# Stored parts loaded two to a transfer, and one product for the last blocks of value and gate

### What does this kernel compute?

```python
xn = _layernorm(x)                                  # x: 1 x 4096 x 256
x = x + attention(xn) + ffn(xn)

# attention: h = 16 heads, d = 16, n = 4096
qkv = einsum('bnk,ok->bno', xn, (sigmoid(mask) > 0.5) * qkv_weight)
attn = softmax(einsum('bhid,bhjd->bhij', q, k) * 256 ** -0.5)
out = einsum('bhij,bhjd->bhid', attn, v)            # then out projection and bias

# ffn: 2 layers; HID = 682
q, k, v = split(shift_token(x) @ wqkv)              # l2norm, scales, rotary xpos
x = x + local_attention(q, k, v) @ wo               # window 128 and the one before it
h = layernorm(shift_token(x)) * lg + lb
a, g = split(h @ w1 + b1, 2)                        # w1: 256 x 1364, a and g: 682 each
x = x + (a * gelu(g)) @ w2 + b2
```

### What does the change do?

The four 16-row copies in `k_max` are parts 0, 1, 0, 1: one DMA now brings parts 0 and 1 together (32 rows). The copies in `q_max` are parts 0, 0, 1, 1: one DMA now brings one part twice, by a broadcast source. In the queue's order, `q_max` of group 0 comes before the first keys, `q_max` of group 1 after the last of group 0's keys, and at the end of the first phase the rows of maxima come ahead of the second half of group 1's keys. In the feed-forward part the weights `w1` get 22 columns of zeros between the value half and the gate half, and the last 42 gate columns are moved right behind them: one product of 106 output rows gives the last value block in rows 0 to 41 and the last gate block in rows 64 to 105. The gate step of the last pair then holds one block. ScalarE reads the gate block from rows 64 to 105, with a bias of its own at those rows, and its Gelu writes it to rows 0 to 41. `w1` is loaded by three DMAs in place of one.

```diff
--- before.py
+++ after.py
@@ -60,6 +60,8 @@
 HID = int(D * 4 * 2 / 3)
 MT = (HID + P - 1) // P
 MLAST = HID - (MT - 1) * P
+GATE_ROW = 64
+GATES = HID + GATE_ROW
 ST = 2 * WIN
 PAIRS = LH // 2
 MASKED = -1e30
@@ -337,7 +339,8 @@
 
         wqkv = sb("wqkv", [P, 2, 3 * INNER])
         wo = sb("wo", [P, PAIRS, D])
-        w1 = sb("w1", [P, 2, 2 * HID])
+        w1 = sb("w1", [P, 2, 2 * HID + GATE_ROW - MLAST])
+        b1_last = sb("b1_last", [P, L, 2, MT])
         w2 = sb("w2", [P, MT, D])
         ln_gb = sb("ln_gb", [P, L, 2, 2])
         b1 = sb("b1", [P, L, 2, MT])
@@ -422,7 +425,7 @@
         v_link, v_lng, v_gate, v_xn, v_norm, v_rest, a_p2, v_p3 = (
             sem(x) for x in ("v_link", "v_lng", "v_gate", "v_xn", "v_norm", "v_rest", "a_p2", "v_p3"))
         t_xT, a_xn, a_xnT, t_tile, t_v, a_p1, a_vt = (sem(x) for x in ("t_xT", "a_xn", "a_xnT", "t_tile", "t_v", "a_p1", "a_vt"))
-        g_xs, g_set = sem("g_xs"), sem("g_set")
+        g_xs, g_set, g_pad, d_last = sem("g_xs"), sem("g_set"), sem("g_pad"), sem("d_last")
 
         t_mx, v_mx, v_minus, t_mT, v_mp = (sem(x) for x in ("t_mx", "v_mx", "v_minus", "t_mT", "v_mp"))
         t_s, a_exp, t_pv, v_acc, t_ot, v_den, v_o = (
@@ -490,20 +493,23 @@
                 sp.dma_start(dst, a[name].partition_broadcast(P)).then_inc(d_bias, 16)
             sp.dma_start(ln_gb[:], a["ln_gb"]).then_inc(d_small, 16)
             sp.dma_start(b1[:], a["b1"]).then_inc(d_small, 16)
+            sp.dma_start(b1_last[GATE_ROW:GATE_ROW + MLAST], a["b1"][0:MLAST]).then_inc(d_last, 16)
 
             def load_k_max(hg, hp, chunks, done):
                 cols = slice(chunks.start * CQ, chunks.stop * CQ)
                 for rg in range(2):
-                    for r, part in enumerate(K_MAX):
-                        at, row = 64 * rg + HD * r, (hg * HG + hp + 2 * rg) * HD
-                        sp.dma_start(k_max[at:at + HD, hp, cols], k_parts[part, row:row + HD, cols]).then_inc(done, 16)
+                    row = (hg * HG + hp + 2 * rg) * HD
+                    for at in range(64 * rg, 64 * rg + MROWS, 2 * HD):
+                        sp.dma_start(k_max[at:at + 2 * HD, hp, cols], k_parts[0:2, row:row + HD, cols]).then_inc(done, 16)
 
             def load_q_max(hg):
                 for hp in range(2):
                     for rg in range(2):
-                        for r, part in enumerate(Q_MAX):
-                            at, row = 64 * rg + HD * r, (hg * HG + hp + 2 * rg) * HD
-                            sp.dma_start(q_max[at:at + HD, hg % 2, hp, :], q_parts[part, row:row + HD, :]).then_inc(d_qm[hg % 2], 16)
+                        row = (hg * HG + hp + 2 * rg) * HD
+                        for part in range(2):
+                            at = 64 * rg + 2 * HD * part
+                            twice = q_parts[part:part + 1, row:row + HD, :].to_broadcast([2, HD, CQ])
+                            sp.dma_start(q_max[at:at + 2 * HD, hg % 2, hp, :], twice).then_inc(d_qm[hg % 2], 16)
 
             def load_q(hg):
                 rows = slice(hg * HG * HD, (hg + 1) * HG * HD)
@@ -538,14 +544,14 @@
                 if c == NC // 2:
                     for b in range(SPARE):
                         sp.wait_ge(d_parts[b], 16 * stored(split_of[c, False, 0], b))
+                    load_q_max(0)
                     for hp in range(2):
                         load_k_max(0, hp, range(0, NC // 2), d_km_half[0])
-                    load_q_max(0)
-                    load_q_max(1)
             for b in range(SPARE):
                 sp.wait_ge(d_parts[b], 16 * stored(len(SPLITS), b))
             for hp in range(2):
                 load_k_max(0, hp, range(NC // 2, NC), d_km_half[1])
+            load_q_max(1)
             sp.wait_ge(t_xT, NC)
             load_q(0)
             load_q(1)
@@ -556,11 +562,11 @@
                 load_values(k)
             for k in range(RING):
                 load_keys(k)
-            for hp in range(2):
-                sp.wait_ge(t_mx, MAXP * (3 + hp) // 4)
-                load_k_max(1, hp, range(NC), d_km[hp])
+            sp.wait_ge(t_mx, MAXP * 3 // 4)
+            load_k_max(1, 0, range(NC), d_km[0])
             sp.wait_ge(v_mp, 4)
             load_max_rows(0)
+            load_k_max(1, 1, range(NC), d_km[1])
 
             for hg in range(NHG):
                 if 1 <= hg < NHG - 1:
@@ -597,6 +603,8 @@
         @block.gpsimd
         def _(pool):
             g = nc.gpsimd
+            g.memset(w1[:, :, HID:HID + GATE_ROW - MLAST], 0.0).then_inc(g_pad, 1)
+            pool.wait_ge(g_pad, 1)
             g.memset(v_stage[:], 1.0).then_inc(g_set, 1)
             pool.wait_ge(g_set, 1)
             g.memset(kT[:], 0.0).then_inc(g_set, 1)
@@ -615,7 +623,10 @@
                 g.dma_start(wo[:], a["wo"][l]).then_inc(d_wo, 16)
 
             def load_w1(l):
-                g.dma_start(w1[:], a["w1"][l]).then_inc(d_w1, 16)
+                last = HID - MLAST
+                g.dma_start(w1[:, :, 0:HID], a["w1"][l, :, :, 0:HID]).then_inc(d_w1, 16)
+                g.dma_start(w1[:, :, GATES - MLAST:GATES], a["w1"][l, :, :, HID + last:2 * HID]).then_inc(d_w1, 16)
+                g.dma_start(w1[:, :, GATES:GATES + last], a["w1"][l, :, :, HID:HID + last]).then_inc(d_w1, 16)
 
             def load_w2(l):
                 full = (MT - 1) * P
@@ -757,11 +768,11 @@
                         after(pe, v_o, hg - 1)
                 if i % (MAXP // 2) == 0:
                     if hg == 0:
-                        pe.wait_ge(d_km_half[i // 32], 16 * 16)
+                        pe.wait_ge(d_km_half[i // 32], 8 * 16)
                     else:
-                        pe.wait_ge(d_km[i // 32], 8 * 16 * hg)
+                        pe.wait_ge(d_km[i // 32], 4 * 16 * hg)
                 if i == 0:
-                    pe.wait_ge(d_qm[hg % 2], 16 * 16 * (hg // 2 + 1))
+                    pe.wait_ge(d_qm[hg % 2], 8 * 16 * (hg // 2 + 1))
                 for rg in range(2):
                     r = slice(64 * rg, 64 * rg + MROWS)
                     ins = mm(ps[:, bank + rg, :], q_max[r, hg % 2, hp, w * P:w * P + P], k_max[r, hp, ch * CQ:ch * CQ + CQ],
@@ -943,7 +954,7 @@
                 f, lo = FFN0[t], first_fed(t)
                 if p == 0 and j == 0:
                     pe.wait_ge(a_hT, f + 1)
-                    pe.wait_ge(d_w1, (TILES[t][0] + 1) * 16)
+                    pe.wait_ge(d_w1, (TILES[t][0] + 1) * 48)
                 if p == 1 and j == 1:
                     pe.wait_ge(a_a, f * MT + 2)
                 if p == 2 and j == 0:
@@ -951,9 +962,11 @@
                 if p == 2 and j == 1:
                     pe.wait_ge(a_a, f * MT + 4)
                 for m in (2 * p, 2 * p + 1):
-                    k = P if m < MT - 1 else MLAST
+                    if m == MT - 1 and j == 1:
+                        continue
+                    k = P if m < MT - 1 else GATE_ROW + MLAST
                     for kk in range(2):
-                        at = j * HID + m * P
+                        at = j * GATES + m * P
                         ins = mm(ps[0:k, F0 + (2 * p + j) % 3, (m % 2) * ST + lo:(m % 2) * ST + ST], w1[:, kk, at:at + k],
                                  hT[:, kk, lo:], start=(kk == 0), stop=(kk == 1))
                 ins.then_inc((t_wa, t_wg)[j], 1)
@@ -1221,6 +1234,12 @@
                 f, lo = FFN0[t], first_fed(t)
                 act.wait_ge(t_wg, f * (MT // 2) + m // 2 + 1)
                 act.wait_ge(d_small, 48)
+                if m == MT - 1:
+                    act.wait_ge(d_last, 16)
+                    rows = slice(GATE_ROW, GATE_ROW + MLAST)
+                    nc.scalar.activation(g_sb[rows, m, lo:], ps[rows, F0 + m // 2 * 2 % 3, ST + lo:2 * ST], ACT.Identity,
+                                         bias=b1_last[rows, TILES[t][0], 1, m:m + 1]).then_inc(a_gb, 1)
+                    return
                 nc.scalar.activation(g_sb[0:k, m, lo:], ps[0:k, F0 + (m // 2 * 2 + 1) % 3, (m % 2) * ST + lo:(m % 2) * ST + ST], ACT.Identity,
                                      bias=b1[0:k, TILES[t][0], 1, m:m + 1]).then_inc(a_gb, 1)
 
@@ -1228,7 +1247,7 @@
                 lo = first_fed(t)
                 act.wait_ge(a_gb, FFN0[t] * MT + MT)
                 nc.scalar.activation(g_sb[:, 0:MT - 1, lo:], g_sb[:, 0:MT - 1, lo:], ACT.Gelu).then_inc(a_g, 1)
-                nc.scalar.activation(g_sb[0:MLAST, MT - 1, lo:], g_sb[0:MLAST, MT - 1, lo:], ACT.Gelu).then_inc(a_g, 1)
+                nc.scalar.activation(g_sb[0:MLAST, MT - 1, lo:], g_sb[GATE_ROW:GATE_ROW + MLAST, MT - 1, lo:], ACT.Gelu).then_inc(a_g, 1)
                 nc.scalar.activation(table_load[:], ident[:, 0:1], ACT.Exp)
 
             def local(t, r, quarter):
```

### Where does the old version spend its time?

How to read it: one execution, slowest core, us unless ns; L and a number is a source line. 1 busy time by engine, 2 the same in 40 slices (tenths; PEclk the granted TensorE clock), 3 DMA queues, 4 the chain that set the end, 5 groups by cost and what they waited for, 6 DMA issues and landing times.

```text
span 846.5 us, 10967 instructions; the slowest of 8 cores (843.0 to 846.5 us)
## 1 busy us (share of the span) xinstructions
PE 736.0 (87%) x3882; PEld 311.7 (37%) x3882; DVE 510.7 (60%) x846; ACT 479.1 (57%) x986; POOL 155.3 (18%) x172
## 2 busy tenths in 40 slices
PE   4897978785969898999879888899998999999987
PEld 2464545432435322333423223233333332233433
DVE  6665758878954668775464776658866553311201
ACT  1654633231535547776553565587765556898672
POOL 3012253023220024110002031242120020511000
PEclk9989989896898999999989999999999999999989
DMA  7787577302140302455413030670320202220000
GB/s 206 202 217 190 138 220 151 71 1 43 19 64 1 43 8 40 105 85 97 76 67 83 1 63 7 97 124 31 51 41 10 38 2 42 59 51 1 1 0 26
DMA packets 37085, 58.60 MB, mean 69 GB/s; under 512 B 6375, under 2 KB 25191, under 8 KB 35747
## 3 DMA queue, kind: packets, MB, share of 16 engines
q1 hardware_dynamic: 31798, 43.87, 26.3%
q0 software_dynamic: 2064, 10.88, 4.6%
q10 hardware_dynamic: 3168, 3.15, 1.5%
HBM read 46.03 MB, written 11.80 MB: 68 GB/s over the span
## 4 chain that ended last, share of the span: by engine, by line
PE 62%; DVE 17%; ACT 10%; issue 7%; POOL 2%; DMA 1%; SPq 0%; ACTq 0%; DVEq 0%; POOLq 0%
PE ps L803 13%; PE ps L791 11%; DVE maxima L1429 9%; PE ps L767 7%; PE ps L957 7%; PE ps L855 6%; ACT arena L1151 5%; PE ps L970 4%; PE ps L925 2%; PE ps L892 2%; PE ps L916 2%; DMA k_stage<-in_x 1%; PE ps L904 1%; PE ps L1032 1%; PE ps L888 1%
## 5 line engine op out<-in xcount | busy, mean ns | idle before, releaser
L1429 DVE TENSOR_REDUCE maxima<-ps 128x2 f32<-128x1024 f32 x256 | 311.2, 1222 | 142.2 <-PE ps L767 141.4
L1151 ACT ACTIVATE arena<-ps 128x512 f32<-128x512 f32 x512 | 276.3, 599 | 161.4 <-PE ps L791 159.9
L791 PE MATMUL ps<-q_stage,k_stage 99*128 99x512 bf16 x512 | 163.0, 392 | 19.1 <-ACT arena L1151 12.2
L803 PE MATMUL ps<-arena,v_stage 128*32 128x512 f32 x1024 | 139.7, 619 | 0.0
L767 PE MATMUL ps<-k_max,q_max 64*128 64x512 bf16 x512 | 102.7, 400 | 38.5 <-DVE maxima L1429 31.5
L791 PEld LDWEIGHTS ps<-q_stage,k_stage 99*128 99x128 bf16 x512 | 35.5, 97 | 173.5 <-ACT arena L1151 97.9
L855 PE MATMUL ps<-wqkv,xT 128*128 128x512 f32 x148 | 72.9, 617 | 7.9 <-ACT kT L1127 4.6
L767 PEld LDWEIGHTS ps<-k_max,q_max 64*128 64x128 bf16 x512 | 24.7, 94 | 130.5 <-DVE maxima L1429 86.9
L671 POOL TENSOR_TENSOR arena<-arena,tab 128x256 f32<-128x256 f32 x48 | 34.3, 743 | 207.3 <-issue 178.7
L705 POOL TENSOR_TENSOR e_sb<-e_sb,rsum 128x512 f32<-128x512 f32 x38 | 39.4, 1038 | 162.5 <-DVE rsum L1521 162.5
L957 PE MATMUL ps<-e_sb,w 128*128 128x256 f32 (+3 forms) x240 | 59.1, 388 | 2.7 <-ACT e_sb L1207 2.7
(11 more groups left out here) (149 smaller groups left out, 742.1 us busy)
## 6 DMA issues: line engine op xcount, KB each, us to landing
k_stage<-k_parts SPq DMA_DIRECT2D x96, 128.0 KB, 5.2
k_parts<-k_stage SPq DMA_DIRECT2D x16, 384.0 KB, 5.7
k_max<-k_parts SPq DMA_DIRECT2D x48, 128.0 KB, 6.0
v_in<-v_tiles SPq DMA_DIRECT2D x16, 256.0 KB, 6.1
k_stage<-in_x ACTq DMA_DIRECT2D x6, 512.0 KB, 7.1
wqkv<-in_wqkv POOLq DMA_DIRECT2D x2, 1536.0 KB, 12.5
w<-in_w POOLq DMA_DIRECT2D x2, 1364.0 KB, 10.2
v_tiles<-v_in SPq DMA_DIRECT2D x4, 512.0 KB, 7.4
```

The costliest lines, as they stand in the source:

```text
L791: mm(ps[:, score_bank(hg, jt, h), :], k_stage[0:KALL, k % RING, h, at:at + P], q_stage[0:KALL, hg % 2, h, :], start=True, stop=True).then_ ...
L803: ins = mm(ps[VE * h:VE * h + VE, ACC, :], v_stage[:, k % 2, jt % KQT, VE * h:VE * h + VE], probs[:, e % PROBS, :], start=(jt == 0), stop= ...
L1151: nc.scalar.activation(probs[:, e % PROBS, :], ps[:, score_bank(hg, jt, h), :], ACT.Exp).then_inc(a_exp, 1)
L1429: v.tensor_reduce(maxima[:].rearrange("p (r x) c -> p r x c", r=2)[:, :, hp * QW + w, ch:ch + 1], ps[:, bank:bank + 2, :], AX.X, ALU.max). ...
```

### How fast was the old version?

| | us |
|---|---|
| median of 3 runs | 849.67 (849.15 to 851.56) |
| the profiled execution's own time | 848.26 |
| its span, slowest core | 846.5 (cores: 843.0 to 846.5) |
| TensorE matmul busy | 736.0 (87%) |
| VectorE busy | 510.7 (60%) |
| ScalarE busy | 479.1 (57%) |
| GpSimd busy | 155.3 (18%) |
| DMA issues `k_max<-k_parts` | 48 of 128 KB, 32 of 64 KB |
| DMA issues `q_max<-q_parts` | 64 of 16 KB |

### Did it help?

The edit cost 5.9% of the run time.

The changed kernel takes 901.2 us (median of 6 runs, the lowest 897.27) against 849.77 us before: 1.0594 times the time, 95% interval 1.057 to 1.0617, 51 us slower where 5 us less was forecast. The profiled execution took 897.27 us; its slowest core, core 7, has a span of 895.5 us (before: core 5, 846.5 us).

What follows compares the result with a forecast made beforehand. TensorE, busy 87% of the span, was taken to bound the kernel where the change acts. 849.7 less 3.7 (product) and 1.8 us (loads) gives 844.2 us; predicted 844.3 us, range 841.5 to 848.3.

Steps and rivals of the forecast that it cites:

- Fewer transfers with the same bytes change nothing else on the chain.: Loads of the maxima's keys and queries: joining them was taken to have no further effect on the chain; no time priced.
- Later phase ends show no such wait: Ends of later phases: no wait like the 1.82 us before the first scores at the first phase's end.
- The way to the other side: Local layers' freed time turns into waits, and larger or later key/query loads delay the first phase 2–3 us; ends near 851.5 us.
- The product: Local layers' hidden product: dropping the gate step's 42-row half saves 4.6 us, 3.7 us after about a fifth given back.
- The order of the queue: End of first phase: maxima's rows issued ahead of remaining key loads land before TensorE runs out of work, gaining 1.8 us.
- VectorE's and ScalarE's waits give some of the product back: Hidden product's chain: VectorE's maxima and ScalarE's exponentials between the steps take back about a fifth of the 4.6 us.

### Why was the prediction wrong?

The prediction was 844.3 us (its sum gives 844.2), a gain of 5 us; the kernel took 901.2 us, a loss of 51 us.

The main cause is the load of the maxima's keys. Joined two parts to a transfer, with the parts as the outermost dimension of the source, it runs on about two of the 16 DMA engines. Of the 256 packets of 8 KB that carry one phase's keys, 1.99 and 1.86 were in flight on average in the two stretches of the load, against 10.9 and 15.2 before; each took 319 ns, so that 128 packets on each of two engines need 41 us, and the load of the second phase ended at 424.7 us where it had ended at 395.6 us. The three rows of maxima, without which the next phase's scores can't start, stand behind it. TensorE waited 44.3 us for them, in two waits of some 22 us, at the ends of the second and third phase; in the kernel before the trace books 0.8 us to them. With the key loads alone doubled the kernel took 899.01 us; with the query loads alone doubled, 849.72 us; with all loads of keys and queries back at 16 rows and all else as changed, 846.88 us; and with the doubled loads kept but the 16 rows outermost, 848.29 us.

Step by step:

- "Fewer transfers with the same bytes change nothing else on the chain." This step failed, and it carries the whole miss. Bytes and number of transfers were counted, not the dimension over which a transfer is spread. The diff shows it: a source of shape 2 x 16 x columns in place of 16 x columns. The Trainium skill, "DMA: Bandwidth & Descriptors", section "Why a DMA increments its semaphore by 16 and not by 1", has the rule: a transfer is split over the largest number of engines up to 16 that divides the slowest dimension of both its sides, which for such a shape is two. The packets in flight, 1.99 and 1.86, agree.
- "Later phase ends show no such wait", which was read as safety. The kernel before issued the rows at 398.4 us, 2.8 us after the last key packet had landed. With that little room in an ordered queue, a load that ended 29 us later became a wait of some 22 us.
- The way to the other side, larger loads that hold the first phase up by two to three microseconds, named the right loads and about the right cost there, but not the place of the loss. The first attention-out product (the local layers' product with `wo`) starts 3.8 us later on average of the cores, at 145.3 us against 141.5 us; with all loads at 16 rows it still starts at 143.5 us, so by these single executions no more than some 2 us of it are the doubled loads'. The cost that counts is at the ends of the second and third phase. Against the kernel with all loads at 16 rows, the changed kernel's cores take 50.3 us longer on average, 1.8 us of it ahead of that product and 48.6 us behind it, and the two waits are 45.0 us of these. TensorE's lower clock after the waits is a likely part of the remaining 3.6 us and was not tried apart.
- The product was right in mechanism, and its size is not contradicted: 3.7 us forecast, 2.8 us measured with it alone (848.93 us against 851.78 us of the kernel before on the same chip, 0.9967 times, interval 0.9 to 4.7 us), and 3.5 us on average of the cores. The working misread one row on the way: it took 20 of the 240 matmul records to write only 42 rows. The forms of that row count 120 products of two records each, so it is 40 records; the 20 that fell out are half of them, as the sum had it.
- The order of the queue, 1.8 us forecast, was about right. At the end of the first phase the first scores now start 0.16 us ahead of the end of the attention-out product, where they had started 1.82 us behind it. The next product of the local layers still waits for VectorE: it starts 0.85 us behind that end, where it was 2.12 us on average of the cores before, so that a gain of 1.3 us reaches it. In the time of the slowest core the order can't be told apart (846.88 us with order and product, 848.93 us with the product alone, intervals that overlap); on average of the cores it is 841.3 us against 843.6 us.
- That VectorE's and ScalarE's waits give some of the product back was argued and is not shown apart.

Both gains together, with all loads at 16 rows, came to 0.9941 times before, 5.0 us (interval 3.1 to 7.0 us), near the 5.5 us of the sum. The sum of the parts that were priced agrees with this; the part that was priced at nothing cost some 56 us, ten times as much.

### What carries over to other kernels?

When a DMA is joined or reshaped, read its outermost dimension, not only bytes and count: here a source with a leading dimension of 2 had two packets in flight where one of 16 had 11 to 15, and turning the two dimensions around gave the loss back. The runs changed this dimension at the source alone. In this profile, issues of up to 10 us beside a busy share of 19% of the DMA engines meant that a few engines were the bottleneck; the line at which the queue stalled was innocent, the query loads, and the cause stood ahead of it. Small transfers on which a phase hangs should not stand behind big ones that run on few engines: in the kernel before they stood behind the same bytes on all engines and cost little: the 1.8 us at the end of the first phase, and 0.8 us more.

### What did the runs show of the hardware that was not expected?

- A transfer on two engines delays small ones behind it: with the key loads alone doubled, the last 4 KB of the maxima's rows, 16 rows of 256 bytes, took up to 24.2 us to land, where the median of all such transfers is 2.2 us, and the stalled issue of a query load in the changed kernel took up to 10.1 us in place of 0.58 us.
- An 8 KB packet took 319 ns on average (25.7 GB/s) with two in flight, and 625 to 868 ns with 11 to 15 in flight. So two engines in place of 16 cost less than their number says: the keys of one phase took 42 us in place of two bursts of 7.7 us, 2.7 times as long.
- The wait costs clock too. The last product before the first of the two waits ended at 411.6 us, and TensorE's granted clock was 1.00 until 415.5 us; it was 0.50, the lower level of 1.2 GHz, from 424.0 to 434.5 us and 0.63 in the 6.5 us after it, where two score products took 1.04 us that take 0.60 us at full clock. It is 1.00 again from 439.4 us. In the kernel before and in the one with all loads at 16 rows, neither of which waits here, it is 1.00 from 400 to 430 us:

```profile
424.00:434.50 10.50, 0.00 (x0) 0.00 (x0) 0.00 (x0) 0.00 (x0) 0.00 (x0) 0.50 0.70 123
434.50:441.00 6.50, 6.21 (x22) 3.92 (x22) 0.68 (x2) 4.28 (x8) 0.00 (x0) 0.63 0.40 111
```
